# Moving a tile's mean matmuls, query product and query scaling within the tokenizer's loop

### What does this kernel compute?

```python
x = features.reshape(b, c, h, s, w, s)            # 32 images, 64 channels, 64x64 pixels, s = 4
reduce_feats = x.mean((3, 5)).reshape(b, c, hw).transpose(0, 2, 1)
unf = x.transpose(0, 1, 2, 4, 3, 5).reshape(b, c, hw, n).transpose(0, 2, 3, 1)
q = _ln(reduce_feats, ln_q_w, ln_q_b) @ Wq.T
kv = _ln(unf, ln_kv_w, ln_kv_b) @ Wkv.T
attn = softmax(einsum('bhpd,bhpnd->bhpn', q * scale, k))
aggre = einsum('bhpn,bhpnd->bhpd', attn, v)
return reduce_feats + aggre @ proj_w.T + proj_b
```

### Which lines change?

On TensorE the query product of tile `t` now stands ahead of the second half of the scores of tile `t - 1`, and the means of tile `t` behind them, ahead of `spread(t - 2, 2)`; they used to stand in the next turn of the loop, behind that spread and `kv(t, 1)`. On VectorE the query scaling stands ahead of the scaling of the scores.

```diff
@@ VectorE's loop
             va_mul(t - 3, 1)
             if first:
                 normalise_first(0)
+            q_scale(t - 1)
             scale_scores(t - 2)
-            q_scale(t - 1)
             scores_max(t - 2)
             va_mul(t - 3, 2)
             shift_scores(t - 2)
@@ TensorE's loop
         for t in range(TILES + 4):
             kv(t - 1, 1)
-            mean(t - 1)
             kv(t - 1, 2)
...
             kv(t - 1, 7)
             spread(t - 2, 1)
             kv(t, 0)
+            q_mm(t)
             scores(t - 1, 1)
-            q_mm(t)
+            mean(t)
             spread(t - 2, 2)
```

### What did one profiled run look like?

The page is one execution under the profiler, slowest core; times in us unless marked ns, Lnnn a source line. Parts: engine busy times, 40 slices in busy tenths (PEclk is TensorE's granted clock), DMA queues, the critical chain, the costliest instruction groups (busy, mean ns, idle before and its releaser), DMA issues.

```text
span 681.0 us, 16806 instructions
## 1 busy us (share of the span) xinstructions
PE 623.5 (92%) x5402; PEld 336.3 (49%) x5402; DVE 547.1 (80%) x991; ACT 460.1 (68%) x934; POOL 459.7 (68%) x451
## 2 busy tenths in 40 slices
PE   3999999999999999986799999986799999999994
PEld 2223333333333333322366566644488877877883
DVE  3589999999999999986579899988577777777772
ACT  3887777777777777742588788864356666565653
POOL 5857988889888988556604566677545555555655
PEclk9999999999999999997899999996799999999999
DMA  8342222333333330000179731112212221211110
GB/s 302 119 166 104 97 105 110 124 124 126 125 124 124 125 124 19 1 13 0 34 115 161 156 143 37 39 42 74 75 42 58 51 58 49 54 49 49 52 28 1
DMA packets 49213, 57.94 MB, mean 85 GB/s; under 512 B 31934, under 2 KB 44710, under 8 KB 46906
## 3 DMA queue, kind: packets, MB, share of 16 engines
q1 hardware_dynamic: 43738, 48.02, 23.8%
q0 software_dynamic: 5120, 6.99, 3.2%
q10 hardware_dynamic: 288, 2.10, 0.8%
HBM read 50.03 MB, written 10.28 MB: 89 GB/s over the span
## 4 chain that ended last, share of the span: by engine, by line
PE 37%; DVE 6%; issue 5%; ACT 1%; POOL 1%; another core or an unknown queue 1%; ACTq 0%; DVEq 0%; POOLq 0%
PE s_logits L2038 11%; PE s_delta L2020 3%; PE s_proj L2020 3%; PE s_ln L2045 2%; PE s_logits L1752 2%; PE s_proj L1658 2%; DVE x_px L1479 2%; PE s_delta L1680 2%; PE s_ln L2025 1%; PE s_proj L2025 1%; PE s_proj L1668 1%; PE s_proj L1693 1%; PE s_proj L1692 1%; PE s_ln L1639 1%; PE s_ln L1737 1%
## 5 line engine op out<-in xcount | busy, mean ns | idle before, releaser
L2058 POOL DMA_INDIRECT out<-orow,m_rows x96 | 108.1, 1126 | 82.5 <-ACT orow L1996 60.3
L819 PE MATMUL s_proj<-x_px,w_kv 64*64 64x512 f32 x256 | 131.1, 604 | 0.0
L816 PE MATMUL s_proj<-x_px,w_kv 64*64 64x512 f32 x256 | 130.4, 601 | 0.5 <-DVE vec L235 0.3
L2038 PE MATMUL s_logits<-m_xsT,m_w_cur 128*64 128x128 f32 x1344 | 92.3, 279 | 10.2 <-issue 8.8
L1930 DVE TENSOR_TENSOR m_xs<-m_rows 128x768 f32<-128x768 f32 x96 | 91.3, 952 | 9.6 <-ACT m_rows L1973 6.6
L1200 POOL DMA_INDIRECT rows_by_group<-r_pay,r_slot_i x64 | 67.3, 1052 | 43.3 <-issue 9.2
L482 POOL TENSOR_TENSOR half_px<-x_px 128x1024 f32<-128x1024 f32 x30 | 71.4, 2380 | 34.5 <-DMA x_px<-in_x 34.5
L503 POOL TENSOR_TENSOR pre<-va 128x1024 f32<-128x1024 f32 x32 | 76.2, 2381 | 26.5 <-DVE va L601 24.8
L585 DVE TENSOR_TENSOR qk<-s_proj,q 128x512 f32<-128x512 f32 x128 | 85.5, 679 | 8.4 <-PE s_proj L819 6.2
L2038 PEld LDWEIGHTS s_logits<-m_xsT,m_w_cur 128*64 128x64 f32 x1344 | 75.6, 138 | 22.4 <-issue 21.3
L601 DVE TENSOR_TENSOR va<-b_a,v_sb 128x1024 f32<-128x1024 f32 x64 | 78.1, 1220 | 8.4 <-PE b_a L836 8.4
(11 more groups left out here) (306 smaller groups left out, 1731.9 us busy)
## 6 DMA issues: line engine op xcount, KB each, us to landing
x_px<-in_x SPq DMA_DIRECT2D x15, 2048.0 KB, 7.8
m_rows<-rows_by_group SPq DMA_DIRECT2D x96, 72.0 KB
wt<-in_w2T SPq DMA_DIRECT2D x8, 512.0 KB
rows_by_group<-rows_by_group SPq DMA_DIRECT2D x1, 2286.0 KB
x_px<-in_x ACTq DMA_DIRECT2D x2, 1024.0 KB, 6.2
out<-orow,m_rows POOLq DMA_INDIRECT x96, 2.2
rows_by_group<-r_pay,r_slot_i POOLq DMA_INDIRECT x64
wt<-in_w2T SPq DMA_DIRECT2D x2, 256.0 KB
```

The source lines that it names most:

```text
L816: mm(b_k[i][LO, :], w_kv[LO, 0, LO], px(t, j, LO), start=True, stop=True)
L819: mm(b_k[i][HI, :], w_kv[HI, 0, HI], px(t, j, HI), start=True, stop=True).then_inc(done["kv_product"], 1)
L2038: t = mm(ob[(j + 1) % 2][C * h:C * h + C, 0:P], w_cur[:, i + h, u, :], xsT[:, i + h, u, :], start=u == 0, stop=u == KT - 1)
L2058: nc.gpsimd.indirect_dma_start(out_d, bass.IndirectOffsetOnAxis(ap=rows[:, i, ID0:ID0 + 1].bitcast(I32), axis=0), orow[:, i, :], None, bou ...
```

### What were the times without the change?

| | |
|---|---|
| median of 3 runs | 682.15 us (678.63 to 682.8) |
| profiled execution, its time / its span | 682.84 us / 681.0 us |
| granted TensorE clock, mean | 0.975 |
| TensorE matmul busy | 623.5 us, 92% |
| VectorE busy | 547.1 us, 80% |
| ScalarE busy | 460.1 us, 68% |
| GpSimd busy | 459.7 us, 68% |

### What happened to the run time?

The kernel now needs 3.3% more time.

The kernel takes 704.81 us (699.23 to 710.15, 10 runs) against 681.72 us before in the runs beside it. The ratio is 1.033 with a 95% interval of 1.029 to 1.036, so the change makes it slower by 23 us. Every ratio here compares fast runs of a kernel with fast runs of the kernel before taken beside them, so it can differ by some tenths of a per cent from the quotient of two medians. The granted TensorE clock is 0.976 over the span of 705.5 us, against 0.975 over 681.0 us.

The account below looks back on a forecast made before the run. TensorE was taken to bound the tokenizer. A standstill of about 1.9 us a tile less 0.3 us of saved shape changes is 1.6 us, over 14 tiles 22 us, giving 704 us, range 695 to 712.

Parts of the forecast that it names:

- TensorE bounds the tokenizer: Mid-tokenizer, TensorE issues without a break, busy 31.99 of 32.00 us, so its waits cost the kernel the same; tile about 17.8 us.
- the chain still takes about 3.7 us behind the means: Per tile: spread, value product, score shift, first query-key product, which frees the third key/value group's bank; still about 3.7 us.
- TensorE stands still for about 1.9 us: Per tile, behind the means: TensorE has only the spread and one key/value group, then idles about 1.9 us.
- 3.7 less 1.7 us: Per tile: VectorE's path of about 3.7 us, less TensorE's spread and one key/value group, about 1.7 us.
- the saved weight-shape changes give 0.3 us: Means beside scores, both with 32-column weights, save two shape changes a tile, 0.1 to 0.15 us each; 0.3 us deducted.
- the means need not wait for the query scaling: On TensorE at the means: query scaling ahead of score scaling makes them ready in time, so no wait there.
- VectorE would not catch up: In the tokenizer, the standstill stays in 14 tiles, 22 us in all; slower by over 1% had chance 0.89.
- The other side: VectorE catches up elsewhere, only saved changes stay, 16 times 0.3 us: 678 us; no own chance, within 1% had 0.07.

### Why was the prediction right?

The forecast was 704 us in a range of 695 to 712, slower by over 1% with a chance of 0.89. Measured were 704.81 us against 681.72 us. The main cause is a wait of TensorE, 14 times 1.75 us or 24.5 us in all, ahead of the third key/value group of a tile. This group may write its bank only when VectorE's first query-key product has read it. On VectorE's list that product stands behind a value product, which needs TensorE's spread of the weights. With the means ahead of the spread, TensorE has too little left to do while this chain runs.

**That TensorE bounds the tokenizer.** Right, but with less margin than its busy share shows. It was busy 31.99 of 32.00 us before, and a wait of 1.75 us a tile lengthened the tile by nearly as much. Yet in the kernel before the third key/value group already started 0.73 us behind the start of the query-key product, tile after tile. In the changed kernel, where it waits for that product, the distance is 0.74 us; with two value products moved on VectorE's list, so that the wait is gone, it is 1.22 us. So the chain was already at the edge before. By an estimate it cost some 0.07 us a tile: this group started 1.92 us behind the means, and in the kernel with the means behind the spread, where the next group has no such wait, it started 1.85 us behind them. The profile shows no idle time there, as it counts from the modelled ends of matmuls. The tile's period was put at about 17.8 us; it was 18.16 us before and 19.77 us after. The error does not enter the sum, which goes by differences.

**That the chain still takes about 3.7 us behind the means.** Right in size. The third key/value group starts 3.70 us after the spread. With the value product moved behind the query-key product, which leaves TensorE's list as it is, the kernel took 684.9 us. With only the score shift moved out of the chain, 0.66 us, the wait fell by 0.66 us a tile and the kernel took 693.99 us. One reading behind the figure was off: it took the chain before the change to start with the spread too. In the trace before, VectorE waited for the scores, and the value product at 213.44 us followed the maximum of the scores without a wait for the spread:

```profile
210.75 1.06 PE L846 MATMUL b_s<-qk,sel 128*32 128x512 f32 x8
211.88 0.70 DVE L622 TENSOR_TENSOR b_s<-b_s,rkv 128x512 f32<-128x512 f32 x1 [0.63 <-PE b_s L846]
...
212.84 0.68 DVE L629 TENSOR_REDUCE mx<-b_s 128x32 f32<-128x512 f32 x1
```

So the change did not only take the means out of an old loop. It moved the start of the chain that ends last from the scores to the spread.

**That TensorE stands still for about 1.9 us.** Right in size, though the terms given, 3.7 less 1.7 us, make 2.0. From the start of the last records of the key/value group ahead (231.36) to the next group (233.72) it takes 2.36 us, where such records follow each other in 0.43 us otherwise, so 1.93 us are lost. The profile reports 1.75 us because it counts idle time from the modelled end of a matmul, not from the time at which the next could have been issued.

**That the saved weight-shape changes give 0.3 us.** Right in net: 1.93 us less 0.3 us is about the 1.62 us by which the period grew. With two value products moved back on VectorE's list, so that TensorE waited neither for the query-key product nor for the addition to the output, and with TensorE's order kept, the period was 17.76 us. That is 0.39 us below that of before, of which by the estimate above 0.07 us is what the chain cost before already. The gaps are visible in the starts: the scores follow the key/value product ahead of them by 0.54 us before, where the usual step is 0.43 us, and the means now follow the scores, which take two such steps, in 0.88 us. At 0.11 us each, the two saved changes would give 0.2 us; where the rest comes from was not separated. The Trainium skill, page "TensorEngine Tiling (Array Packing)", section "Tiling Modes", says that changing the tiling mode drains TensorE. This trace agrees, with a gap of about 0.11 us at that change.

**That the means need not wait for the query scaling.** Right: TensorE waited for it 0.9 us in the whole kernel, in two waits of the first tiles.

**What the prediction left out.** The moves of the query product and the query scaling were given no price. With them alone and the means in their old place the kernel took 684.49 us, a ratio of 1.003 (1.000 to 1.007), and TensorE waited 0.21 us in a typical tile, because the scores end later and VectorE's list sets the query-key product. In the changed kernel this is hidden inside the longer chain. Nor did the sum have the 1.3 us by which the first scores start later (27.3 against 26.0 us), which are not shown to come from the change. That the total still came out within 1 us is in part luck.

**That VectorE would not catch up.** Right. The order of its list ties the query-key product to the spread in every tile, and the wait comes back 14 times out of 14. The other side was that VectorE catches up and only the saved changes stay, put at 678 us, though 16 times 0.3 us off 682.15 us is 677.4 us. It was not reached even with two value products moved so that no wait was left in the steady part. That kernel took 680.48 us, and in its trace the stage behind the tokenizer took 43.4 us instead of 39.7 us.

### What carries over to other kernels?

Where two engines, each with its own list in order, pass work back and forth, find the loop of links between them and ask what the bounding engine does meanwhile: work that looks movable may be what fills that time. Here 1.9 us of matmuls moved ahead of such a chain cost 1.62 us a turn, though no work was added and some 0.3 us of gaps were saved. An engine that shows no idle time can still be at the edge of a wait, so compare the starts with those of a tile that does wait. The cure can lie on the other engine: here one value product moved behind the query-key product gave back 20 of 23 us by the medians, 17 by the ratios. Then look at what that pushed back, as the next link may already be tight.

### What was not expected?

Almost no link had slack. Taking the value product of the third spread out of the chain that cost 24.5 us uncovered a wait of 0.58 us a tile for the addition to the output, and moving only the query uncovered one of 0.21 us. VectorE is busy 29.31 us of 32.00 us in the kernel before, and moving an instruction of 1.22 us in its list was enough to make TensorE wait elsewhere.

A steady part that was 0.39 us a tile faster did not measurably shorten the kernel (680.48 us, ratio 0.998, 0.995 to 1.001). In the execution profiled, the slowest of its ten, the last scores started 4.5 us earlier, and the hand-over behind them gave 3.7 us of that back: 2.7 us of TensorE's busy time, at a granted clock of 0.80 instead of 0.87, and 1.0 us of idle time.
